# Model-axis attention: unit pairs transposed as one group, values in one group per head pair, projections in a bank of their own

**Trace summary.** How to read it: one execution, slowest core, us unless ns; L and a number is a source line. 1 busy time by engine, 2 the same in 40 slices (tenths; PEclk the granted TensorE clock), 3 DMA queues, 4 the chain that set the end, 5 groups by cost and what they waited for, 6 DMA issues and landing times. The chain is left out here.

```text
span 3785.0 us, 53782 instructions
## 1 busy us (share of the span) xinstructions
PE 3249.7 (86%) x17236; PEld 2186.4 (58%) x17332; DVE 2039.4 (54%) x4041; ACT 1743.2 (46%) x4658; POOL 1492.8 (39%) x1101
## 2 busy tenths in 40 slices
PE   7899799999999993465689898989995888859999
PEld 5666344444444441222477777777774666647777
DVE  4333566666666654888466656566664444342221
ACT  3333466666666664445444444444442455441111
POOL 2121355555554551111166676676774333310000
PEclk8888899999999996777799999999996877779999
DMA  2000100000000003111322322323223101030000
GB/s 78 33 33 23 39 15 19 14 19 11 22 11 22 11 14 117 36 42 35 108 95 77 124 78 92 112 89 101 90 68 111 41 6 46 23 135 34 33 22 12
DMA packets 76080, 198.23 MB, mean 52 GB/s; under 512 B 5792, under 2 KB 7328, under 8 KB 72736
## 3 DMA queue, kind: packets, MB, share of 16 engines
q1 hardware_dynamic: 75936, 196.27, 15.6%
HBM read 162.56 MB, written 33.69 MB: 52 GB/s over the span
## 5 line engine op out<-in xcount | busy, mean ns | idle before, releaser
L778 POOL TENSOR_TENSOR ma_probs<-ma_probs,ma_rsum 128x512 f32<-128x512 f32 x512 | 520.3, 1040 | 487.4 <-DVE ma_rsum L798 487.2
L1573 POOL TENSOR_TENSOR sb_terms<-sb_terms 128x1040 f32<-128x1040 f32 (+2 forms) x160 | 518.7, 3242 | 339.6 <-DVE sb_terms L1656 332.0
L792 DVE TENSOR_REDUCE ma_negmax<-ma_scores 128x1 f32<-128x512 f32 x512 | 327.3, 681 | 124.6 <-PE ma_scores L934 123.8
L859 ACT ACTIVATE ma_probs<-ma_scores,ma_negmax 128x512 f32<-128x512 f32 x512 | 347.7, 686 | 20.1 <-DVE ma_negmax L792 15.5
L943 PE MATMUL ma_work<-ma_ident,ma_probs 128*128 128x128 f32 x2048 | 309.6, 284 | 10.1 <-DVE ma_kT_low L806 6.9
L943 PEld LDWEIGHTS ma_work<-ma_ident,ma_probs 128*128 128x128 f32 x2048 | 217.5, 141 | 136.2 <-issue 112.2
L881 ACT COPY ma_probsT<-ma_work 128x512 f32<-128x512 f32 x256 | 149.9, 586 | 215.6 <-PE ma_work L943 215.6
L954 PE MATMUL ma_obank<-ma_probsT,ma_v 128*64 128x512 f32 x1024 | 247.8, 605 | 0.8 <-ACT ma_probsT L881 0.8
L1656 DVE TENSOR_SCALAR sb_terms<-sb_idx,sb_table 128x520 f32<-128x520 int32 x512 | 241.2, 542 | 0.0
L320 POOL TENSOR_TENSOR gq_probs<-gq_probs,gq_rsum 128x512 f32<-128x512 f32 x128 | 132.9, 1039 | 233.9 <-DVE gq_rsum L382 233.8
L1730 ACT ACTIVATE sb_probs<-sb_ring,sb_negmax 128x128 f32<-128x128 f32 x256 | 90.5, 365 | 282.8 <-DVE sb_negmax L1631 282.8
(11 more groups left out here) (318 smaller groups left out, 7709.0 us busy)
## 6 DMA issues: line engine op xcount, KB each, us to landing
sb_w_raw<-in_sb_packs SPq DMA_DIRECT2D x66, 768.0 KB, 4.6
sb_wv_raw<-in_sb_w_quads SPq DMA_DIRECT2D x16, 1024.0 KB, 5.5
sb_idx<-in_tm_indices SPq DMA_DIRECT2D x32, 260.0 KB, 2.7
looked_up<-sb_found SPq DMA_DIRECT2D x32, 260.0 KB, 5.0
tm_row_low<-looked_up SPq DMA_DIRECT2D x5, 1040.0 KB, 12.0
sa_x<-in_x SPq DMA_DIRECT2D x4, 1024.0 KB, 9.2
sa_xres<-in_x SPq DMA_DIRECT2D x4, 1024.0 KB, 7.6
stream<-sa_y SPq DMA_DIRECT2D x4, 1024.0 KB, 5.2
```

Of the source, the lines that this page charges most:

```text
L778: pool.tensor_tensor(probs[:, r, :], probs[:, r, :], rsum[:, r:r + 1].broadcast_to([P, D]), ALU.mult).then_inc(probs_ready, 1)
L792: dve.tensor_reduce(negmax[:, u % KEPT:u % KEPT + 1], scores[u % RING][:, :], AX.X, ALU.max, negate=True).then_inc(negmax_ready, 1)
L859: act.activation(probs[:, r, :], scores[u % RING][:, :], ACT.Exp, bias=negmax[:, r:r + 1], accum_out=sums[:, r:r + 1]).then_inc(exps_ready, 1)
L1573: pool.tensor_tensor(out, left, right, ALU.add).then_inc(sums_made, 1)
```

**Old kernel.**

- time, median of 3 runs (lowest to highest): 3783.56 us (3783.07 to 3786.88)
- the profiled execution: its time, its span: 3786.86 us, 3785.0 us
- busy: TensorE matmul, weight load: 3249.7 us (86%), 2186.4 us (58%)
- busy: VectorE, ScalarE, GpSimd: 2039.4 us (54%), 1743.2 us (46%), 1492.8 us (39%)
- `ma` matmuls: transposes x2048, values x1024: 309.6 us (284 ns each), 247.8 us (605 ns each)
- granted TensorE clock, 470 to 1380 us: 1.00

**Reference program.**

```python
def _L0_xattn_ref(x, context, W_q, W_kv, W_out, b_out):
    NUM_HEADS = 8
    DIM_HEAD = 64
    scale = DIM_HEAD ** (-0.5)
    xs = jnp.swapaxes(x, 1, 2)            # 16 x 512 x 128
    cs = jnp.swapaxes(context, 1, 2)
    q = xs @ W_q                          # 128 -> 512
    kv = cs @ W_kv                        # 128 -> 1024
    k, v = jnp.split(kv, 2, axis=-1)
    ...                                   # q, k, v to (batch, 8 heads, 512, 64)
    attn = jnp.einsum('bhqd,bhkd->bhqk', q * scale, k)
    attn = jax.nn.softmax(attn, axis=-1)
    out = jnp.einsum('bhqk,bhkd->bhqd', attn, v)
    out = out.transpose(0, 2, 1, 3).reshape(b, n, INNER)
    out = out @ W_out + b_out
    return jnp.swapaxes(out, 1, 2)

x = x + _L0_xattn_ref(_layernorm(x, axis=-1), ctx_2048, L0_xattn_W_q, L0_xattn_W_kv, L0_xattn_W_out, L0_xattn_b_out)
```

**Modification.**

`EXTRAS` holds one projection per step, each in one bank `ebank`, which the output product now uses too (the bank `y_bank` is gone; the first eight projections rotate over `ebank` and the two work banks). The work banks hold transposes alone, the even unit's in `work[0]` and the odd unit's in `work[1]`. TensorE's order in a step is scores, projection, (output product), transposes, values. The transposes of both units wait together, for both units' probabilities and both banks. The values product of a pair is one group in one step of four, where it was two halves in two. ScalarE's order in a step is exponential, projection copy, exponential, copy of the transposes; VectorE's is reciprocal, maximum, reciprocal, maximum, low part, copy of the transposes.

```diff
-    EXTRAS = {3: [("V", 0), ("V", 1)], 4: [("V", 2), ("V", 3)], 5: [("Q", 0)], 7: [("K", 0)], 8: [("Q", 1)],
-              9: [("K", 1)], 12: [("Q", 2)], 13: [("K", 2)], 14: [("Q", 3)], 15: [("K", 3)]}
+    EXTRAS = {2: ("V", 0), 3: ("V", 1), 4: ("V", 2), 5: ("V", 3), 7: ("Q", 0), 8: ("K", 0), 9: ("Q", 1),
+              10: ("K", 1), 11: ("Q", 2), 12: ("K", 2), 13: ("Q", 3), 14: ("K", 3)}
+    OUT_STEP = 6
+    order = list(EXTRAS.values())
...
-        y_bank = st.bank("y_bank")
+        ebank = st.bank("ebank")
+        first_banks = [ebank] + work
...
+        def bank_of(b, key):
+            return ebank if b is not None else first_banks[first_uses.index(key) % len(first_banks)]
...
             def batch(b, first, last):
                 for s in range(STEPS):
-                    for key in extras(s, last):
-                        if key[0] != "V":
-                            low_part((b, last, key))
                     if s + 1 < STEPS or not last:
                         inverse_sum(b, 2 * s + 2)
+                    if s + LOOK < STEPS or not last:
+                        row_max(b, 2 * s + 4)
+                    if s + 1 < STEPS or not last:
                         inverse_sum(b, 2 * s + 3)
                     if s + LOOK < STEPS or not last:
-                        row_max(b, 2 * s + 4)
                         row_max(b, 2 * s + 5)
-                    probs_out((b, last, ("PT", 2 * s + 1)))
+                    key = extra(s, last)
+                    if key is not None and key[0] != "V":
+                        low_part(b, key)
+                    probs_out(b, 2 * s + 1)
...
-                    if s == 5 and not first:
+                    if s == OUT_STEP and not first:
                         output(b - 1)
...
             def batch(b, first, last):
                 for s in range(STEPS):
-                    for key in extras(s, last):
-                        (value_out if key[0] == "V" else high_part)((b, last, key))
                     if s % T == 3 and not (first and s == 3):
                         pair_out(b if s > 3 else b - 1, (s // T - 1) % PAIRS)
-                    probs_out((b, last, ("PT", 2 * s)))
                     if s + LOOK < STEPS or not last:
                         exps(b, 2 * s + 4)
+                    key = extra(s, last)
+                    if key is not None:
+                        (value_out if key[0] == "V" else high_part)(b, key)
+                    if s + LOOK < STEPS or not last:
                         exps(b, 2 * s + 5)
+                    probs_out(b, 2 * s)
...
-            def transpose_probs(use):
-                u = use[2][1]
-                pe.wait_ge(probs_ready, use[0] * U + (u + 1))
-                bank = take(use)
-                for m in range(T):
-                    ins = pe.transpose(bank[:, m * P:(m + 1) * P], probs[:, u % KEPT, m * P:(m + 1) * P], ident[:, :])
-                ins.then_inc(work_done, 1)
-
-            def attend(b, last, m, half):
-                if half == 0:
-
-                    for e in range(2):
-                        copied(pe, (b, last, ("PT", 2 * (m * T + T - 1) + e)))
-                    pe.wait_ge(o_copied, b * PAIRS + (m + 1))
-                for t in (2 * half, 2 * half + 1):
+            def transpose_probs(b, s):
+                pe.wait_ge(probs_ready, b * U + (2 * s + 2))
+                for e in range(2):
+                    pe.wait_ge(t_copied[e], b * STEPS + (s + 1))
+                for e in range(2):
+                    for m in range(T):
+                        ins = pe.transpose(work[e][:, m * P:(m + 1) * P], probs[:, (2 * s + e) % KEPT, m * P:(m + 1) * P], ident[:, :])
+                    ins.then_inc(t_done, 1)
+
+            def attend(b, m):
+                for e in range(2):
+                    pe.wait_ge(t_copied[e], b * STEPS + ((m + 1) * T + 1))
+                pe.wait_ge(o_copied, b * PAIRS + (m + 1))
+                if m == 0:
+                    pe.wait_ge(e_free, b * len(order) + (T + 1))
+                for t in range(T):
                     for e in range(2):
                         ins = pe.matmul(obank[e * DH:(e + 1) * DH, :], v[:, t, 2 * m + e, :], probsT[m % 2][e][:, t, :],
                                         start=t == 0, stop=t == T - 1)
-                if half == 1:
-                    ins.then_inc(av_done, 1)
+                ins.then_inc(av_done, 1)
...
             def batch(b, first, last):
                 for s in range(STEPS):
-                    for key in extras(s, last):
+                    if s + LOOK < STEPS or not last:
+                        if s + LOOK >= STEPS:
+                            pe.wait_ge(e_free, b * len(order) + (order.index(("K", 0)) + 2))
+                        score(b, s + LOOK)
+                    key = extra(s, last)
+                    if key is not None:
                         if key == ("Q", 0):
                             pe.wait_ge(xn_ready, b + 2)
+                            pe.wait_ge(y_ready, b + 1)
                         if key == ("K", 0):
                             pe.wait_ge(ctx_in, (b + 2) * 16)
-                        project((b, last, key))
-                    if s + LOOK < STEPS or not last:
-                        if s + LOOK == STEPS:
-                            copied(pe, (b, last, ("K", 0)))
-                        score(b, s + LOOK)
-                    for e in range(2):
-                        transpose_probs((b, last, ("PT", 2 * s + e)))
-                    if s % T in (1, 2) and not (first and s < T):
+                        project(b, key)
+                    if s == OUT_STEP and not first:
+                        output(b - 1, b * len(order) + (T + 1))
+                    transpose_probs(b, s)
+                    if s % T == 2 and not (first and s < T):
                         if s < T:
-                            attend(b - 1, False, PAIRS - 1, s % T - 1)
+                            attend(b - 1, PAIRS - 1)
                         else:
-                            attend(b, last, s // T - 1, s % T - 1)
-                    if s == 4 and not first:
-                        output(b - 1)
```

More of the change, by code:

```diff
@@ L638, in model_axis_attention, with extra @@
     SCALE = DH ** -0.5
-    EXTRAS = {3: [("V", 0), ("V", 1)], 4: [("V", 2), ("V", 3)], 5: [("Q", 0)], 7: [("K", 0)], 8: [("Q", 1)],
-              9: [("K", 1)], 12: [("Q", 2)], 13: [("K", 2)], 14: [("Q", 3)], 15: [("K", 3)]}
[L643 to L647, removed]
+    EXTRAS = {2: ("V", 0), 3: ("V", 1), 4: ("V", 2), 5: ("V", 3), 7: ("Q", 0), 8: ("K", 0), 9: ("Q", 1),
+              10: ("K", 1), 11: ("Q", 2), 12: ("K", 2), 13: ("Q", 3), 14: ("K", 3)}
+    OUT_STEP = 6
+    order = list(EXTRAS.values())
     first_uses = [(kind, m) for m in range(PAIRS) for kind in "QK"]
-    FIRST, WORK = len(first_uses), len(uses_of(False))
-    assert FIRST % 2 == 0 and WORK % 2 == 0
-    index = {last: {key: i for i, key in enumerate(uses_of(last))} for last in (False, True)}
+    def extra(s, last):
+        key = EXTRAS.get(s)
+        return None if key is None or (last and key[0] != "V") else key
     with Stage(nc, "ma") as st:
@@ L678, in model_axis_attention @@
         obank = st.bank("obank")
-        y_bank = st.bank("y_bank")
+        ebank = st.bank("ebank")
+        first_banks = [ebank] + work
         w_in, x_in_s, ctx_in, xres_in, stored = (st.sem(s) for s in ("w_in", "x_in", "ctx_in", "xres_in", "stored"))
-        consts, made = st.sem("consts"), st.sem("made")
+        consts, ident_made = st.sem("consts"), st.sem("ident_made")
         chain, var_ready, rstd_ready, xn_ready = (st.sem(s) for s in ("chain", "var_ready", "rstd_ready", "xn_ready"))
-        work_done = st.sem("work_done")
-        work_free = [st.sem(f"work_free{i}") for i in range(2)]
+        t_done, e_done, e_free, first_done, first_free = (
+            st.sem(s) for s in ("t_done", "e_done", "e_free", "first_done", "first_free"))
+        t_copied = [st.sem(f"t_copied{i}") for i in range(2)]
         high_ready, scores_done, negmax_ready, exps_ready, rsum_ready, probs_ready, av_done, o_copied = (
@@ L696, in over_batches, with made, freed, split_of @@
             body(BATCHES - 1, False, True)
[L698 to L719, removed]
+        def made(eng, b, key):
+            if b is None:
+                eng.wait_ge(first_done, first_uses.index(key) + 1)
+            else:
+                eng.wait_ge(e_done, b * len(order) + (order.index(key) + 1))
+        def bank_of(b, key):
+            return ebank if b is not None else first_banks[first_uses.index(key) % len(first_banks)]
+        def freed(b):
+            return first_free if b is None else e_free
+        def split_of(key):
+            kind, n = key
             parts = qT if kind == "Q" else kT
             return parts[0][:, n, :], parts[1][:, n, :]
[L723 to L728, removed]
-            u = use[2][1]
+        def highs(b, key):
```

(95 more changed lines are left out.)

2 lines of the change are left out of this document (removed).

**Effect.** New time over old: 0.9932, so faster.

The changed kernel takes 3757.95 us (median of 4 runs, 3756.61 to 3759.07) against 3783.32 us before (4 runs, 3781.67 to 3786.88): 25.4 us less, ratio 0.9932, 95% interval 0.9914 to 0.9949.

What follows compares the result with a forecast made beforehand. The prediction took TensorE to bound the stage. Per batch it summed -3.2 - 0.3 + 2.2, some -1.0 to -1.3 us, times 16 about -17 us, giving 3767 us, range 3738 to 3797 us.

Steps and rivals of the forecast that it cites:

- the sum a batch: Over one batch of the stage: -3.2 - 0.3 + 2.2, some -1.0 to -1.3 us, times 16 about -17 us.
- TensorE sets the pace, and no matmul goes away: In the steady stretch TensorE is busy 741.80 of 755 us; only its waiting or overlong matmul groups can shrink.
- The waits around the transposes: Sixteen transpose groups wait for work banks or probabilities, about 3.2 us a batch with short waits beside; own banks remove most.
- Joining the values, parting the V projections: On TensorE, joining value halves saves 0.1 to 0.15 us, four times a batch; single V projections cost about 0.3 us.
- The new waits: About 2.2 us a batch: projection-bank loop about 0.6 us twice, ScalarE's late transposes copy about 0.8 us, some lost slack.
- The way it could have ended slower: Values in one block starve ScalarE and VectorE: 16 steps wait 0.2 us more each, about 3817 us; slower, chance 0.21.

**Why the prediction was right, and where a term was off.**

**The outcome.** The forecast was 3767 us, in a range of 3738 to 3797, and a gain of about 17 us. The kernel went from 3783.3 to 3758.0 us, a gain of 25.4 us. The side and the range were right; the sum a batch was put at -1.0 to -1.3 us and was -2.0 us. In part the total came near by luck: two terms were off in opposite directions, and in the profiled executions the changed stage became 31.4 us shorter while the stage ahead of it, whose code is the same, ended 5.1 us later.

**The main cause.** Before, transposes and projections shared two PSUM banks in turn. A step transposes the probabilities of two units, one for each head of a pair. In a step with a Q or K projection the second unit's transposes waited for their bank until ScalarE and VectorE had both copied the projection out of it; where the trace shows this wait by itself, it is 0.18 to 0.29 us long and ends with VectorE's low part of a K projection. Giving the Q and K projections the idle bank of the output product, with one of them a step later, took the kernel before from 3784.3 to 3747.9 us: the batch fell by 2.28 us and the transposes' part of it by 2.26. Moving that one projection alone left the time at 3787.0 us. So the separate bank is worth more than the 2.00 us a batch that the whole change gained. The Trainium skill, PSUM — Partial Sum Buffer, "Summary: rules for kernel authors", says to aim a matmul at a different bank while one is being read and to guard PSUM with semaphores by bank. The traces agree in so far as aiming eight projections a batch at another bank took 2.28 us off it; no run here let an engine read a bank that TensorE was writing.

**TensorE sets the pace, and no matmul goes away.** The prediction began there, and it held: TensorE was busy 741.80 of 755 us in the steady stretch before, and 725.42 us after, with 3 per cent more matmuls done.

**The waits around the transposes.** The prediction put the time that the transposes wait, for a bank or for their probabilities, at 3.2 us a batch, said that banks of their own remove most of it, and entered all of it. The size was right: 16 groups of 1.02 us, which the transposes of a step take from their start to that of the next group when nothing holds them, make 16.3 us, and before they took 3.23 us more than that. The transposes' part fell by 3.88 us a batch; the other 0.65 us is that the groups which now follow a projection or the output product take 0.97 us. The bank was not all of the 3.23 us: with the separate bank for Q and K alone the transposes' part fell by 2.26 us, about 0.2 of which are shorter groups. The rest lay behind the V projections, which still shared the work banks, in the pace at which VectorE empties the new bank (0.30 us), and in two steps without a projection, in which the second unit's transposes took about 0.2 us more and GpSimd's probabilities ended a wait of 0.20 us. Which part of the change removed that rest was not run apart.

**The mis-sized step: shorter groups.** Apart from the joined values, the sum had no term for what a group costs by its neighbours. Eight Q and K projections took 8.33 us a batch ahead of the scores and 7.70 us between scores and transposes, -0.63 us; the transposes behind them gave the 0.65 us above. Those 1.3 us are more than the whole difference between forecast and result. With the projection put ahead of the scores again, groups that did not wait took 1.05 and 1.02 us again instead of 0.96 and 0.97. But the place against the scores is not what counts: in the kernel before with the separate bank, a Q projection directly behind transposes took 0.95 us though scores came next, and those transposes 0.93 us. A projection and transposes side by side are short in either order; what in TensorE makes the difference was not isolated.

**Joining the values, parting the V projections.** The forecast was a saving of 0.4 to 0.6 us a batch and a cost of 0.3 us, entered as -0.3 us net. Measured: values -0.61, V projections +0.06, and the output product, which had no term, +0.09. The cost of single V projections was overrated; the saving was at the upper bound.

**The new waits.** The forecast was 2.2 us a batch, the measurement 2.98 us. Its two main places were right: 1.92 us ahead of the Q and K projections, where 1.2 us was forecast, and 1.04 us in steps without a projection, where ScalarE copies the transposes behind both exponentials, against 0.8 us. The first is a loop: the high part of a projection on ScalarE, its low part on VectorE, the copy of transposes and the maxima there, and an exponential on ScalarE ahead of the next high part. It turns in 3.28 us, not in the 3.4 us assumed, but TensorE needs only 0.90 + 0.96 + 0.97 = 2.83 us for such a step and not 3.0, so it waits more. That it is this loop is shown: with the second exponential ahead of the projection's copy the turn grew by 0.67 us to 3.95 us, and the kernel took 3813.5 us. For the second place there is the trace alone, which shows a wait of 0.83 us ended by ScalarE's copy.

**The way it could have ended slower.** It was feared that values in one block starve ScalarE and VectorE, so that every step waits 0.2 us more. A mechanism of that kind exists, at a smaller size and only ahead of the Q and K projections: with the values in halves the waits fell by 0.91 us a batch while the values cost 0.60 us more, so the batch fell by 0.29 us. The kernel took 3745.6 us, 12.4 us less, but 5.5 us of that lie in the unchanged stage ahead. Joining the values was therefore a small loss, though each joined group is shorter.

**The rest of the change.** Waiting for both units' transposes together is neutral: with the units' transposes apart the kernel took 3754.4 us and the batch 0.13 us less. VectorE's new order, the V projections one by one, the output product in the projections' bank and the new steps of the projections were not run apart.

**What to carry to other kernels.**

When short groups and long-held ones rotate through the same buffers, look at which group waits for a buffer that something slow still drains, and give the slow user a buffer that is idle in those steps, even one that serves another purpose elsewhere; here that alone gave a batch of 62.17 us, against 62.45 us for a redesign of the whole order. Sum each kind of group from start to next start over one steady batch, before and after: it separates waits removed, groups grown shorter and new waits, which the total hides. Where a producer's place in one engine's order and the consumer's place in another's form a loop, look at both before moving one: here moving the projection on TensorE alone cost 256 us.

**What the runs showed that was not expected.**

- The order of neighbouring groups on TensorE changes their length. A 128x512 fp32 projection between values and fp32r scores took 1.05 us to the next start, and eight transposes between scores and scores 1.02 us. Side by side they took 0.96 and 0.97 us with the projection first, and 0.95 and 0.93 us with the transposes first.
- In the kernel with the projection ahead of the scores the granted clock fell again and again within a stage that otherwise has it in full. Its windows view from 500 to 1300 us shows a mean of 0.94, between the two levels of 1.2 and 2.4 GHz, with TensorE busy for 659 of 800 us; the kernels before and after show 1.00, the upper level throughout, busy for 786 and 768 us. One fall, in the same view:

```profile
500.00:1300.00 800.00, 659.45 (x3215) 326.37 (x3211) 404.86 (x943) 390.58 (x962) 338.43 (x332) 0.94 0.04 13
...
1240.00:1245.00 5.00, 3.21 (x19) 1.67 (x18) 2.71 (x6) 2.41 (x6) 1.43 (x2) 1.00 0.11 40
1245.00:1250.00 5.00, 4.09 (x16) 2.52 (x16) 2.71 (x6) 2.41 (x6) 1.99 (x3) 0.55 0.00 0
...
1260.00:1265.00 5.00, 5.00 (x22) 1.68 (x24) 1.46 (x4) 2.48 (x7) 1.68 (x2) 1.00 0.00 0
```

  TensorE was busy for 3.21 of 5 us at the upper level; in the next 5 us the clock was for the most part at the lower one, and eight transposes there took 1.97 us instead of 1.09. The steady batches of this kernel differ, from 77.9 to 81.3 us, where those of every other kernel repeat to within 0.1 us. How much of its 256 us is the clock's and how much the chain's was not separated.
- The first matmul of the changed stage, behind a stage whose code is the same everywhere, came 400 to 402.4 us into the span in seven of the eight profiled executions and at 405.5 us in that of the changed kernel; nothing run here explains it.
